# Reordering the first work and the last bias products of a three-layer transformer block kernel

## The diff under test

At the start: VectorE merges the two query weights before it copies the turned input, and makes the low value weights before the small identity; the transposes of the input stand after the second key and no longer after the third; the second value stands ahead of the image products; the four factor products of the second halves of the value and key weights stand together behind the image products; the third value stands ahead of the first scores. The first image products go to bank 2 and no longer to bank 7, with which a wait of a factor product goes, and the fifth value uses the other bank. The first value waits for each part of its weights where it is used, and no longer for all of them ahead. At the end: the two bias products of the second tile stand behind those of the first, ahead of the first hidden products, and in the output phase two roundings each come ahead of an output product.

```diff
--- before.py
+++ after.py
@@ -233,7 +233,7 @@
         s_view = [a[:].rearrange("p (b j) -> p b j", b=TB) for a in s_bank]
         wo_bank = [bank[7], bank[1]]
         lora_bank = dict(zip(MERGES, (bank[n] for n in (0, 1, 2, 3, 4, 5, 4, 5, 6, 7, 6, 7, 7, 6, 7, 6))))
-        ipa_bank = bank[7]
+        ipa_bank = [bank[2], bank[7]]
         weight_bank = [bank[7], bank[6], bank[7], bank[6]]
 
         t6, t7 = turn
@@ -251,7 +251,7 @@
 
         def value_bank(j):
 
-            return k_bank if j < G and j % 2 == 0 else v_bank
+            return k_bank if j <= G and j % 2 == 0 else v_bank
 
         def group(i):
 
@@ -472,12 +472,12 @@
             def image_copy(h):
 
                 act.wait_ge(S["ipa_full"], 2 * h + 1)
-                act.activation(image[:, h * HALF:(h + 1) * HALF], ipa_bank[:2 * IMAGE], ACT.Copy).then_inc(S["ipa_done"], 1)
+                act.activation(image[:, h * HALF:(h + 1) * HALF], ipa_bank[h][:2 * IMAGE], ACT.Copy).then_inc(S["ipa_done"], 1)
 
             def image_keys_copy(h):
 
                 act.wait_ge(S["ipa_full"], 2 * h + 2)
-                src = ipa_bank[:, 0:G * B * IPA].rearrange("p (h n) -> p h n", h=G)
+                src = ipa_bank[h][:, 0:G * B * IPA].rearrange("p (h n) -> p h n", h=G)
                 act.activation(kipa[:, G * h:G * h + G, :], src, ACT.Copy).then_inc(S["ipa_done"], 1)
 
             def key_copy(i):
@@ -599,12 +599,12 @@
             weight_high("v", 0, wv_hi, a_wv, "wv_hi_ready")
             query_copy(0)
             value_copy(0)
+            value_copy(1)
             image_copy(0)
-            value_copy(1)
             image_keys_copy(0)
             weight_high("v", 1, wv_hi, a_wv, "wv_hi_ready")
+            value_copy(2)
             exps(0)
-            value_copy(2)
             value_copy(3)
             weight_high("k", 1, wk_hi, a_wk, "wk_hi_ready")
             exps(1)
@@ -975,13 +975,13 @@
             merge("k", 1)
             keys_low(0)
             first_norm()
-            xnT_copy()
             merge("q", 0)
             merge("q", 1)
+            xnT_copy()
             merge("v", 0)
             merge("v", 1)
+            values_low()
             low_identity()
-            values_low()
             merge("v", 2)
             merge("v", 3)
             maxima(0)
@@ -1076,7 +1076,7 @@
         def _(pe):
 
             lora_bank_free = {("v", 2): ("lora_merged", nth("v", 0)), ("v", 3): ("lora_merged", nth("v", 1)),
-                              ("k", 2): ("q_done", 1), ("k", 3): ("ipa_done", 2),
+                              ("k", 2): ("q_done", 1),
                               ("q", 2): ("lora_merged", nth("k", 2)), ("q", 3): ("lora_merged", nth("k", 3)), ("o", 0): ("ipa_done", 4), ("o", 1): ("q_done", 2),
                               ("o", 2): ("lora_merged", nth("o", 0)), ("o", 3): ("lora_merged", nth("o", 1))}
 
@@ -1113,14 +1113,14 @@
                     pe.wait_ge(S["lora_merged"], nth("q", 3))
                 for k in range(CK):
                     for a in range(2):
-                        m = pe.matmul(ipa_bank[a * IMAGE:(a + 1) * IMAGE], ipaT[:, k, :], w_ipa[h][:, a, k, :], start=(k == 0), stop=(k == CK - 1))
+                        m = pe.matmul(ipa_bank[h][a * IMAGE:(a + 1) * IMAGE], ipaT[:, k, :], w_ipa[h][:, a, k, :], start=(k == 0), stop=(k == CK - 1))
                 m.then_inc(S["ipa_full"], 1)
 
             def image_keys(h):
 
                 pe.wait_ge(S["ipa_done"], 2 * h + 1)
                 for p in range(G):
-                    m = pe.transpose(ipa_bank[:, p * B * IPA:(p + 1) * B * IPA], image[0:B * IPA, h * HALF + p * P:h * HALF + (p + 1) * P],
+                    m = pe.transpose(ipa_bank[h][:, p * B * IPA:(p + 1) * B * IPA], image[0:B * IPA, h * HALF + p * P:h * HALF + (p + 1) * P],
                                      ident[0:B * IPA, 0:B * IPA])
                 m.then_inc(S["ipa_full"], 1)
 
@@ -1146,7 +1146,7 @@
                 if i == G:
 
                     pe.wait_ge(S["wk_split"], 2 * n + 2)
-                    pe.wait_ge(S["v_done"], 3)
+                    pe.wait_ge(S["v_done"], G + 1)
                 if h == 0:
                     pe.wait_ge(S["ctx_split"], t + 1)
 
@@ -1165,7 +1165,7 @@
             def values(j):
                 n, tile = j // G, j % G
                 t = n // GROUPS
-                if j == 0 or j == G:
+                if j == G:
 
                     pe.wait_ge(S["wv_split"], n + 2)
                 pe.wait_ge(S["ctx_split"], t + 1)
@@ -1173,11 +1173,15 @@
                 if j < 2:
                     pe.wait_ge(S["k_done"], j + 3)
                 else:
-                    pe.wait_ge(S["v_done"], j - 1 if j < G else j)
+                    pe.wait_ge(S["v_done"], j - 1 if j <= G + 1 else j)
                 at, cols = slice(tile * P, (tile + 1) * P), half_of(n)
                 parts = ((ctx_hi[t], wv_hi[:, 0, cols]), (ctx_hi[t], wv_lo[:, 0, cols]), (ctx_lo[t], wv_hi[:, 0, cols]),
                          (ctx_re[t], wv_hi[:, 1, cols]), (ctx_re[t], wv_lo[:, 1, cols]))
                 for k, (c, w) in enumerate(parts):
+                    if j == 0 and k in (0, 3):
+                        pe.wait_ge(S["wv_hi_ready"], 1 + k // 3)
+                    if j == 0 and k in (1, 4):
+                        pe.wait_ge(S["wv_split"], 1 + k // 4)
                     m = pe.matmul(value_bank(j)[:], c[:, at], w, start=(k == 0), stop=(k == len(parts) - 1))
                 m.then_inc(S["v_full"], 1)
 
@@ -1473,20 +1477,20 @@
             lora_product("v", 0)
             lora_product("v", 1)
             keys(1)
+            first_transposes()
             keys(2)
-            first_transposes()
             keys(3)
             queries(0)
             values(0)
+            values(1)
             image_products(0)
             lora_product("v", 2)
             lora_product("v", 3)
-            values(1)
-            image_keys(0)
             lora_product("k", 2)
             lora_product("k", 3)
+            image_keys(0)
+            values(2)
             scores(0)
-            values(2)
             values(3)
             lora_product("q", 2)
             lora_product("q", 3)
@@ -1575,10 +1579,10 @@
             c_turn_input(0)
             c_round_input(0)
             c_hidden_bias(0, 1)
+            c_hidden_bias(1, 0)
+            c_hidden_bias(1, 1)
             c_hidden(0)
             c_turn_input(1)
-            c_hidden_bias(1, 0)
-            c_hidden_bias(1, 1)
             c_round_input(1)
             c_turn_hidden(0, 0)
             c_hidden(1)
@@ -1586,11 +1590,11 @@
             c_round_hidden(0, 0)
             c_round_hidden(0, 1)
             c_turn_hidden(1, 0)
-            c_output(0, 0)
             c_turn_hidden(1, 1)
             c_round_hidden(1, 0)
+            c_output(0, 0)
+            c_round_hidden(1, 1)
             c_output(0, 1)
-            c_round_hidden(1, 1)
             c_output(1, 0)
             c_output(1, 1)
```

## The program it belongs to

```python
def cross(x, context):
    lora = lambda t, down, up, alpha: t @ down @ up * (alpha[0] / 32)
    q_in = x @ Wq + lora(x, q_down, q_up, q_alpha)
    org, ipa = context[:, :252, :], context[:, 252:, :]
    k_in = org @ Wk + lora(org, k_down, k_up, k_alpha)
    v_in = org @ Wv + lora(org, v_down, v_up, v_alpha)
    out = attention(q_in, k_in, v_in) + attention(q_in, ipa @ Wk_ipa, ipa @ Wv_ipa)
    return out @ Wo + bo + lora(out, o_down, o_up, o_alpha)

def ffn(x):
    h = lowprec_linear(x, w_fc, b_fc)      # both operands block-quantized, + bias
    return lowprec_linear(gelu(h), w_proj, b_proj)

x = x + cross(layernorm(x), ctx_768)
x = x + self_attention(layernorm(x))
x = x + ffn(layernorm(x))
```

## Where the time went without the edit

| what | value |
|---|---|
| time, median of 3 runs (lowest to highest) | 165.25 us (165.02 to 165.53) |
| profiled execution: own time, span of its slowest core | 165.25 us, 162.9 us |
| spans of the 8 cores | 161.4 to 162.9 us |
| granted TensorE clock, all cores | 1.000 |
| busy share: PE, PEld, DVE, ACT, POOL | 94%, 67%, 62%, 47%, 16% |
| chain that ended last: PE, DVE, issue, ACT | 58%, 23%, 14%, 3% |

### Profiler output for the unedited kernel

How to read it: one execution, slowest core, us unless ns; L and a number is a source line. 1 busy time by engine, 2 the same in 40 slices (tenths; PEclk the granted TensorE clock), 3 DMA queues, 4 the chain that set the end, 5 groups by cost and what they waited for, 6 DMA issues and landing times.

```text
span 162.9 us, 3647 instructions; the slowest of 8 cores (161.4 to 162.9 us)
## 1 busy us (share of the span) xinstructions
PE 152.8 (94%) x1418; PEld 109.6 (67%) x1418; DVE 101.7 (62%) x282; ACT 77.3 (47%) x189; POOL 26.5 (16%) x42
## 2 busy tenths in 40 slices
PE   4999789998999999997999999999999999999892
PEld 1335553545666868876789777979928986678491
DVE  0256743399818949999966257462335894991781
ACT  3032352491764726918675475165022254545561
POOL 3231000706010500554210000000060004010100
PEclk9999999999999999999999999999999999999999
DMA  5899999935800003000049926103400340000001
GB/s 140 221 259 274 214 314 211 306 137 191 312 23 0 0 6 100 0 4 0 0 149 298 302 106 212 50 4 129 129 0 4 129 133 4 2 0 6 0 0 64
DMA packets 5318, 18.06 MB, mean 111 GB/s; under 512 B 1227, under 2 KB 1619, under 8 KB 4214
## 3 DMA queue, kind: packets, MB, share of 16 engines
q1 hardware_dynamic: 5302, 17.83, 37.3%
HBM read 16.45 MB, written 1.32 MB: 109 GB/s over the span
## 4 chain that ended last, share of the span: by engine, by line
PE 58%; DVE 23%; issue 14%; ACT 3%; POOL 1%; POOLq 0%; DVEq 0%; ACTq 0%
PE bank L1162 9%; PE bank L1181 7%; PE bank L1229 5%; PE bank L1237 4%; PE bank L1315 3%; PE bank L1210 3%; PE bank L1197 3%; DVE pr L802 3%; PE bank L1407 3%; PE bank L1342 2%; PE bank L1097 2%; PE bank L1116 2%; PE bank L1141 2%; DVE negmax L787 2%; DVE w_amax L827 1%
## 5 line engine op out<-in xcount | busy, mean ns | idle before, releaser
L516 ACT ACTIVATE pT<-bank 128x512 f32<-128x512 f32 x16 | 9.6, 600 | 13.4 <-PE bank L1210 13.4
L494 ACT ACTIVATE v<-bank 128x512 f32<-128x512 f32 (+1 forms) x16 | 9.6, 600 | 11.1 <-PE bank L1181 8.1
L510 ACT ACTIVATE pr<-bank,negmax 128x252 f32<-128x252 f32 x32 | 14.8, 475 | 0.0
L802 DVE TENSOR_SCALAR pr<-pr,rinv 128x252 f32<-128x252 f32 x32 | 13.4, 460 | 0.6
L485 ACT ACTIVATE kT<-bank 128x504 f32<-128x504 f32 x16 | 9.6, 601 | 6.4 <-PE bank L1162 6.4
L809 DVE COPY oT<-bank 128x256 f32<-128x256 f32 x8 | 3.4, 423 | 14.3 <-PE bank L1229 14.3
L435 POOL TENSOR_TENSOR rstd<-var,minus_half 128x1 f32<-128x1 f32 (+1 forms) x4 | 2.5, 616 | 54.4 <-DVE var L693 40.9
L419 POOL TENSOR_TENSOR w_q<-w_raw,w_unit 128x1024 bf16<-128x1024 f32 x4 | 7.7, 1917 | 21.2 <-DVE w_raw L855 21.2
L1210 PE MATMUL bank<-ident,pr 128*128 128x128 f32 x64 | 10.1, 280 | 0.8 <-DVE pr L803 0.8
L787 DVE TENSOR_REDUCE negmax<-bank 128x2 f32<-128x504 f32 x16 | 10.8, 672 | 0.0
L1210 PEld LDWEIGHTS bank<-ident,pr 128*128 128x128 f32 x64 | 7.2, 140 | 4.8 <-issue 2.7
(11 more groups left out here) (166 smaller groups left out, 356.6 us busy)
## 6 DMA issues: line engine op xcount, KB each, us to landing
w_ipa<-in_W_ipa SPq DMA_DIRECT2D x2, 768.0 KB, 16.1
ctx_raw<-in_ctxT SPq DMA_DIRECT2D x2, 514.0 KB, 12.1
a_wq<-in_Wq SPq DMA_DIRECT2D x2, 512.0 KB, 12.5
a_wv<-in_Wv SPq DMA_DIRECT2D x2, 512.0 KB, 11.9
a_wo<-in_Wo SPq DMA_DIRECT2D x1, 1024.0 KB, 7.3
w_raw<-in_w_fc SPq DMA_DIRECT2D x1, 1024.0 KB, 7.6
w_raw<-in_w_proj SPq DMA_DIRECT2D x1, 1024.0 KB, 9.7
b_wq<-in_b_Wq SPq DMA_DIRECT2D x1, 1024.0 KB, 7.3
```

The source lines that it names most:

```text
L510: m = act.activation(pr[q][:, b, 0:ORG], s_view[q][:, b, 0:ORG], ACT.Exp, bias=negmax[q][:, 0, b:b + 1], accum_out=sums[q][:, 0, b:b + 1])
L802: dve.tensor_scalar(pr[q][:, b, 0:ORG], pr[q][:, b, 0:ORG], rinv[q][:, 0, b:b + 1], None, ALU.mult)
```

## A guess before measuring

The prediction took TensorE at the start to be bound by a chain through VectorE. About 1.0 us at the scores and 0.7 us at the end made 1.7 us; minus a little for new waits, 163.7 us, range 163.0 to 164.8.

## On the chip

New time over old: 0.984, so faster.

The changed kernel takes 162.2 us (median, 161.95 to 164.15) beside 165.16 us of the kernel before on the same chips: a ratio of 0.984 (95% interval 0.9811 to 0.9874), 3.0 us less. Three of its four runs lie between 161.95 and 162.35 us; the fourth took 164.15 us, with its longest core at a mean granted clock of 0.989. The forecast was 163.7 us with a range from 163.0 to 164.8; the direction was right, the gain nearly twice as large.

The account below looks back on a forecast made before the run.

Parts of the forecast that it names:

- the start: Up to the first scores: gains 1.03, 0.59 and 0.6 us less 1.2 us, about 1.0 us earlier.
- the end: After the loop: bias products (about 0.43 us) and first output product (0.44 us) leave the chain; last output product 0.7 us earlier.
- the factor products: Before the scores: last three factor matmuls took 1.51 us against about 0.8 us undisturbed; 0.6 us to win.
- The queries' wait: At the start: queries idle 1.03 us for the merged query weight; merging first should remove it.
- The first value's wait: At the start: first value idle 0.59 us for its low weights; earlier weights and waits by part should remove it.
- the value put ahead of the scores: Before the first scores: the third value now precedes them, a loss of 1.2 to 1.4 us.
- The bank wait: Last factor matmuls before the scores: bank 2 frees them of the image copy, worth 0.6 us.
- all behind moves along: From the scores through VectorE to the loop, loads included: all should move with the start, keeping 1.0 us.
- The strongest way to slower: Normalisations beside GpSimd's context split: one more meeting on the chain, 1.9 us, no end gain, 166.15 us; slower 0.06.

## Review

### Why the time fell by 3.0 us and not by 1.6

The main cause of the outcome is at the start: TensorE reaches the first scores 2.45 us earlier, counted from the first key product, and nearly all of it stays to the end. Of this 1.79 us are gained on the four factor products behind the image products, 1.06 of them because the two pairs now run beside each other and 0.68 because one of them no longer waits for a bank; 1.04 us are a wait of the queries that is gone; and 0.38 us are lost on a value put ahead. Another 0.8 us come from the order in the feed-forward. The forecast had the start at 1.0 us and the end at 0.7 us. One term of the start, the factor products, carries 1.2 of the 1.4 us that it was short there.

- **The queries' wait, forecast 1.03 us: right.** The queries had sat idle for a weight that VectorE merged only after copying the turned input. They start 1.04 us earlier. With this order alone undone in the changed kernel, the same idle time of 1.03 us returned, the scores came 0.92 us later and the kernel took 163.0 us.
- **The first value's wait less the value put ahead of the scores, forecast 0.59 us won and 1.2 us lost: the balance nearly right, each size a little off.** Three values stand ahead of the scores now, two did before. From queries to image products the kernel takes 4.35 us for two values, where it took 3.97 for one: 0.38 us more, where these terms made 0.6. The first value comes 0.91 us closer behind the queries, not 0.59: the 0.59 us of idle time are counted from the modelled end of the queries (19.66 + 2.02 us), and with no wait the first value starts before that end (20.24 us, where the row of the queries runs from 18.54 to 20.49). The value put ahead costs 1.29 us. No run changed these two alone.
- **The factor products, forecast 0.6 us: wrong, it was 1.8 us.** This is the step that failed. The forecast saw three factor matmuls that took 1.51 us and asked only what they waited for. It kept the products' own time as a fixed cost, about 1.06 us for each pair, wherever they stood. But a pair costs no more time when it stands beside another pair whose factors lie on other partitions. Each product has only 32 rows; the two of the value weights read partitions 0 to 63 and the two of the key weights 64 to 127, so that all four lie on different row groups of the array. Standing together they took 1.07 us, the time of one pair. Moving the key pair away by one value, with no wait added, cost 1.06 us at the scores and took the kernel from 162.2 to 163.43 us. Putting both pairs on the same partitions, with the order kept, cost 0.65 us at the scores when it was 64 to 127, where the small image transposes could still run beside them, and 0.84 us when it was 0 to 63, where they could not; the kernel then took 162.47 and 162.8 us. These two runs show that it is the row groups and not the neighbourhood as such. The Trainium skill says the same of row groups in TensorEngine Tiling (Array Packing), Tiling Modes: "Different tiles can execute LdWeights and Matmul in parallel". The traces agree, 1.07 us for eight matmuls on four row groups beside 1.06 us for four on two. Both lost less than 1.06 us because a pair behind a pair takes two steps of 0.43 us, where between taller products it takes two of 0.53 us. In the trace the weights of a pair behind a pair are loaded 0.42 us ahead of its first matmuls, and those of the first pair only as its matmuls start; that this makes the difference of 0.1 us is a reading of the rows and not tested by itself.
- **The bank wait, all of the forecast's 0.6 us for this term: right by itself.** With only the image products on another bank and the wait gone, the kernel before reached the scores 0.68 us earlier and took 164.58 us beside 165.13. So the 1.79 us between image products and scores are 0.68 for the bank and 1.06 for the neighbours.
- **That all behind moves along: right.** From the scores to the second step's transposes, a stretch that runs through VectorE, both kernels take 11.2 us, and the loop and the second block 105.3 to 105.4 us. The loads moved with it: the feed-forward's first weights were asked for at 36.16 us before and at 33.64 us after, 2.5 us earlier (slowest cores).
- **The strongest way to slower, one more meeting of VectorE and GpSimd: did not come.** The pair of normalisations took 2.54 us after and 2.55 before. In both kernels just one pair further on was nearly as long, 2.09 us at 75.97 us before and at 73.44 us after, so no meeting was added.
- **The end, forecast 0.7 us: right.** The bias products no longer stand between the second tile's transposes and its roundings (0.34 us), and an output product no longer ahead of its roundings (0.44 us). The end alone, put into the kernel before, shortened it by 0.81 us in the trace, and it took 164.43 us beside 165.13.

The sign that was there before the change: in the kernel before, the query and value factor products stood together, and their rows in the timeline start within 0.01 us of each other:

```profile
13.38 0.70 PE L1097 MATMUL bank<-factors_q 32*128 32x512 f32 x2
13.39 0.70 PE L1097 MATMUL bank<-factors_v 32*128 32x512 f32 x2
13.91 0.59 PE L1097 MATMUL bank<-factors_q 32*128 32x512 f32 x2
13.92 0.59 PE L1097 MATMUL bank<-factors_v 32*128 32x512 f32 x2
...
25.47 1.13 PE L1097 MATMUL bank<-factors_v 32*128 32x512 f32 x4
```

Four products within 1.13 us in the first four rows (13.38 to 14.51), two within 1.13 us in the last. The price of putting four together could have been read here.

### What to carry to other kernels

Before a moved matmul is priced at its own time, look at its shape and at its new neighbours: here a pair of products with 32 rows cost nothing beside a pair on other row groups, 0.86 us behind a pair on the same ones, and its full 1.06 us between taller products. The cheapest place to find that price is a stretch of the same trace where such neighbours already stand. When a stall and a short product share a row, ask for both, what the wait costs and what the product would cost elsewhere.

### What the runs showed of the hardware that was not expected

- Four products of 32 rows on four row groups took 1.07 us, two on two row groups 1.06 us; two pairs on the same two row groups took 1.82 us, in steps of 0.53 us and three times 0.43 us.
- Transposes of 16 rows, on partitions 0 to 15, ran beside factor products on partitions 64 to 127 (they started at 25.57 us, while the first pair's row ran from 24.81 to 25.94 us), but not beside products on partitions 0 to 63 (there they started at 26.88 us, 0.86 us behind the second pair).
- The first key product, which waits for loads, started at a median of 10.7 us of the 8 cores in one profiled execution and at 11.2 us in another; a comparison of stages has to start behind it.
